# A four-layer gated block: the opening stage reordered by token halves, with statistics and table loads moved into the recurrence loop

## The diff under test

Convolution, projection and softplus run by halves of 512 tokens, on smaller tiles in a new order. VectorE scales the MLP's down weights and makes the product of state 0; GpSimd starts with state 1 when both halves of `du` are there. The first layernorm statistics are split into 2 tiles in the opening and 6 behind the second scan. The spreads of B and C start once the first half is stored. The expert tables are loaded within the loop, no longer from the opening. The places of the threaded work become tables. Cut to its core:

```diff
+GATES = ((3, 4, 5, 6, 8, 9), (1, 2, 4, 5, 7, 8), (1, 2, 4, 5, 7, 8), (1, 2, 4, 5, 7, 8))
+MAXES = (4, 3, 3)
+SHARES = (7, 6, 6)
+X1_AT = (11, 9, 9)
+X2_AT = (15, 13, 13, 14)
+TURNED = (None, 12, 12, 12)
...
+        sp_e = [arena[:, n * T:n * T + T].rearrange("p (c t) -> p c t", c=NC) for n in (8, 12)]
+        sp_w = [arena[:, n * T:n * T + T].rearrange("p (c t) -> p c t", c=NC) for n in (9, 13)]
... SyncE
-            sp.wait_ge(xd_stored, 32)
+            store_xd(0)
+            sp.wait_ge(xd_stored, 16)
             for g in range(2):
                 spread_b(g)
             for g in range(2 * DS):
+                if g == 2:
+                    store_xd(1)
+                if g + 2 == DS:
+                    sp.wait_ge(xd_stored, 32)
... GpSimd
-            power(0, NT, 1)
-            pool.wait_ge(ld_ffn, 64)
-            pool.wait_ge(dsg_ready, 1)
-            for rows, part_w in ((slice(0, P), slice(0, NI - 1)), (slice(0, LAST), slice(NI - 1, NI))):
-                scaled = down_w[rows, part_w, :]
-                pool.tensor_tensor(scaled, scaled, dsg[rows, :].unsqueeze(1).to_broadcast(list(scaled.shape)), ALU.mult)\
-                    .then_inc(down_w_ready, 1)
-            power(0, TB, 2)
+            power(0, TB, 1)
...
-            pool.wait_ge(du_ready, NC)
-            for g in range(STATES):
+            power(0, TB, 2)
+            pool.wait_ge(du_ready, 2 * NC)
+            for g in range(1, STATES):
                 times_b(g)
...
+            for g in range(2 * DS):
+                if g == 1:
+                    power(TB, NT - TB, 3)
... ScalarE, opening
+            conv_silu(0, 0)
+            copy_in(1, 0)
+            copy_in(1, 1)
+            conv_silu(0, 1)
+            copy_xd(0)
             act.wait_ge(ld_attn, 64)
             copy_qk(0)
+            conv_silu(1, 0)
             act.wait_ge(ld_small2, 16 * 7)
+            for c in range(NC):
+                sp_abs(0, c)
+            normed(xl, 0, 1, xl_ready)
+            conv_silu(1, 1)
             act.activation(gains[:, :], gains[:, :], ACT.Tanh).then_inc(gains_ready, 1)
+            for c in range(NC):
+                sp_exp(0, c)
             copy_xd(1)
             act.activation(A[:, :], A[:, :], ACT.Exp).then_inc(act_step, 1)
+            for c in range(NC):
+                sp_tanh(0, c)
...
+            copy_xlT(0)
+            softmax_exp(0)
+            (sp_abs(1), sp_relu(0), normalise(0), sp_exp(1), copy_attT(0),
+             sp_tanh(1), sp_ln(0), sp_relu(1), sp_ln(1), each for both chunks)
... ScalarE, loop
+            for g in range(B * UNITS):
+                decay(g)
+                if g == 2:
+                    normed(xl, 0, 2, xl2_ready)
+                    copy_x2T(0)
+                if g == UNITS:
+                    act.dma_start(wqp[:, :, :], ...)
+                    act.dma_start(keysT[:, :, :], ...)
+                if g == UNITS + 8:
+                    act.dma_start(e_down[:, :, :], ...)
+                if g == 2 * UNITS + 8:
+                    act.dma_start(e_up[:, :, :], ...)
... VectorE, opening
+            conv_half(0)
+            dve.wait_ge(ld_x, 16)
+            sums(front, front_step, 0, TB)
+            conv_half(1)
...
-            sums(front, front_step, 0, NT)
...
+            (sp_one(0), sp_rounded(0), sp_share(0), minimum of A)
+            normalise(0)
+            scale_down()
+            (sp_sum(0), sp_one(1), sp_rounded(1), sp_share(1), softplus(0))
+            attn.begin(0)
+            x1(0)
+            attn.end()
+            (sp_sum(1), softplus(1))
+            dve.wait_ge(b_loaded[0], 16)
+            for c in range(NC):
+                dve.tensor_tensor(dBu[:, 0, c], du[:, c, span(0)], bbc[:, 0, :], ALU.mult).then_inc(first_ready, 1)
... VectorE, loop
+            for g in range(B * UNITS):
+                scan(g)
+                if g == 1:
+                    sums(front, front_step, TB, NT - TB)
... TensorE, loop
+                if not more:
+                    turn_z(b - 1)
                 down_x2(b)
```

More of the change, by code:

```diff
@@ L175, in build @@
         spa_ready, spl_ready, spi_ready, a_ready = sem("spa_ready"), sem("spl_ready"), sem("spi_ready"), sem("a_ready")
+        spc_ready, spp_ready, sps_ready = (sem("sp%s_ready" % n) for n in "cps")
+        first_ready = sem("first_ready")
         delta_ready, du_ready = sem("delta_ready"), sem("du_ready")
@@ L221, in chunk, with turn_xl_ps, span, at @@
             return P if i < NI - 1 else LAST
-        def turn_ps(i):
+        def turn_xl_ps(i):
             return T_ps if i == 0 else mm_ps
+        def span(h):
+            return slice(h * HT, h * HT + HT)
+        def at(b, table, after=0):
+            return b * UNITS + table[b] + after
+        def part_of(h, c):
+            return h * NC + c + 1
+        def dt_out(h, c):
+            return ps[:, 2 * c, :] if h == 0 else ps[:, 6 + c, :]
         def kept(g):
@@ L268, in _, with store_xd @@
             sp.dma_start(down_w[0:LAST, NI - 1, :], io["down_wT"][full:INTER, :]).then_inc(ld_ffn, 16)
-            for h in range(2):
+            def store_xd(h):
                 sp.wait_ge(xd_ready, h + 1)
-                sp.dma_start(scratch[:, h * HT:h * HT + HT], xdbl[DR:XD, h * HT:h * HT + HT]).then_inc(xd_stored, 16)
+                sp.dma_start(scratch[:, span(h)], xdbl[DR:XD, span(h)]).then_inc(xd_stored, 16)
             def spread_b(g):
@@ L382, in times_c @@
                     .then_inc(hk_ready, 1)
-            pool.wait_ge(du_ready, NC)
-            for g in range(STATES):
+            power(0, TB, 2)
+            pool.wait_ge(du_ready, 2 * NC)
+            for g in range(1, STATES):
                 times_b(g)
[L387 to L399, removed]
+            for g in range(2 * DS):
+                if g == 1:
+                    power(TB, NT - TB, 3)
+                for b in range(B):
+                    if b < B - 1 and g == at(b, X1_AT) // NC + 1:
+                        power((b + 1) * TB, TB, b * 2 + 4)
+                    if g == min(at(b, X2_AT) // NC + 1, 2 * DS - 1):
+                        power(b * TB, TB, b * 2 + (5 if b < B - 1 else 4))
+                if kept(g):
+                    times_c(g)
+                if g + STATES < 2 * DS:
+                    times_b(g + STATES)
+            power(0, TB, 2 * B + 3)
+            power(TB, NT - TB, 2 * B + 4)
             all_added(pool, B)
@@ L411, in _, with copy_in @@
             act.dma_start(dt_w[:, :], io["dt_wT"]).then_inc(ld_xp, 16)
+            def copy_in(h, c):
+                act.wait_ge(in_ps, h * NC + c + 1)
+                act.copy(xpad[:, c, 2 * h:2 * h + 2, DC - 1:PAD],
+                         front_ps[:, c, span(h)].rearrange("p (b s) -> p b s", b=2)).then_inc(xpad_ready, 1)
             act.wait_ge(pads_ready, 1)
[L415 to L418, removed]
+            copy_in(0, 1)
             def normed(dst, i, n, signal):
@@ L459, in _, with sp_ln @@
+            def sp_ln(h, c):
+                act.wait_ge(spc_ready, part_of(h, c))
+                act.activation(sp_w[h][:, c, :], sp_w[h][:, c, :], ACT.Ln).then_inc(spl_ready, 1)
+            act.wait_ge(ld_small, 32)
+            conv_silu(0, 0)
[3 more added lines that the diff above has]
+            copy_xd(0)
             act.wait_ge(ld_attn, 64)
             copy_qk(0)
[L461 to L467, removed]
@@ L485, in _ @@
             for c in range(NC):
[L486 to L504, removed]
@@ L505, in _ @@
-            act.activation(A[:, :], A[:, :], ACT.Exp).then_inc(act_step, 1)
+                sp_tanh(0, c)
             act.wait_ge(act_step, 1)
             act.mul(A[:, :], A[:, :], -1.0).then_inc(act_step, 1)
-            normed(xl, 0, 2, xl2_ready)
-            copy_x2T(0)
+            copy_xlT(0)
+            softmax_exp(0)
+            for c in range(NC):
+                sp_abs(1, c)
+            for c in range(NC):
+                sp_relu(0, c)
+            normalise(0)
+            for c in range(NC):
+                sp_exp(1, c)
@@ L510, in _ @@
+            copy_attT(0)
+            for c in range(NC):
+                sp_tanh(1, c)
+            for c in range(NC):
+                sp_ln(0, c)
+            for c in range(NC):
+                sp_relu(1, c)
+            for c in range(NC):
+                sp_ln(1, c)
             act.wait_ge(a_ready, 1)
-            act.wait_ge(far_ready, NC)
-            act.wait_ge(xl2T_ready, 1)
+            act.wait_ge(spv_ready, NC)
+            act.wait_ge(xlT_ready, 1)
             def copy_zT(i):
@@ L517, in copy_zT, with decay @@
                 act.copy(zT[:, i], mm_ps).then_inc(zT_ready, 1)
-            def decay(b, k):
-                g = b * UNITS + k
+            def decay(g):
                 half, state, c = g // (DS * NC), g // NC % DS, g % NC
+                if state == 0 or state == DS:
+                    act.wait_ge(far_ready, part_of(half, c))
                 if g >= BANKS:
@@ L545, in save_y @@
```

(199 more changed lines are left out.)

111 lines of the change are left out of this document (65 added, 46 removed).

## The computation

```python
x = x + tanh(g_xattn[0]) * attention(layernorm(x), ctx)       # softmax(q k^T), mixes channels of x
x = x + tanh(g_ffn[0])   * gated_mlp(layernorm(x))            # 256 -> 704 -> 256
x = x + tanh(g_xattn[1]) * ssm(ctx, z=layernorm(x))           # below
x = x + tanh(g_ffn[1])   * product_key_experts(x)             # top-8 of 2048 experts, 4 heads

def ssm(ctx, z):
    u = silu(causal_conv4(in_proj(ctx)) + conv_b)             # 256 channels
    dt, Bm, Cm = split(x_proj(u), (8, 16, 16))
    delta = softplus(dt_proj(dt) + dt_b)
    A = -exp(A_log)                                           # 256 x 16
    h[t] = h[t-1] * exp(delta[t] * A) + (delta[t] * u[t]) * Bm[t]
    y[t] = sum over 16 states of h[t] * Cm[t]
    return (y + D * u) * silu(z)
```

## Where the time went without the edit

| | us |
|---|---|
| time, median of 3 runs (392.15 to 398.18) | 394.87 |
| the profiled execution's own time | 390.96 |
| its span | 389.2 |
| VectorE busy | 294.6 (76%) |
| GpSimd busy | 146.9 (38%) |
| ScalarE busy | 146.0 (38%) |
| TensorE busy | 317.7 (82%) |

### One profiled run, no edit

One profiled execution on the slowest core, in us unless ns is written; L12 is line 12 of the kernel. 1 busy time (PEld: TensorE's weight loads), 2 busy tenths in 40 slices (PEclk: granted clock), 3 DMA queues, 4 the chain that ended last, 5 costly groups with the idle time before them and its releaser, 6 DMA issues.

```text
span 389.2 us, 6247 instructions
## 1 busy us (share of the span) xinstructions
PE 317.7 (82%) x2216; PEld 259.6 (67%) x2216; DVE 294.6 (76%) x750; ACT 146.0 (38%) x258; POOL 146.9 (38%) x113
## 2 busy tenths in 40 slices
PE   5571659889997999697448879789959999999797
PEld 2221447667776977575346768678949889988695
DVE  3944677999998997999691997379957996699720
ACT  1449736636825771643522342012311142113100
POOL 5050279989988978897237000000000000000000
PEclk9695769999998999989966999989989999999999
DMA  7669204433343444232000010100210021002100
GB/s 203 230 241 370 77 25 148 158 126 113 114 141 117 115 132 131 97 104 54 0 0 2 1 42 2 40 2 3 67 42 3 0 67 40 0 0 68 42 2 27
DMA packets 21097, 30.62 MB, mean 79 GB/s; under 512 B 3096, under 2 KB 11376, under 8 KB 20816
## 3 DMA queue, kind: packets, MB, share of 16 engines
q1 hardware_dynamic: 17376, 25.11, 21.3%
q10 hardware_dynamic: 3456, 5.04, 3.8%
q0 software_dynamic: 240, 0.16, 0.2%
HBM read 25.97 MB, written 1.18 MB: 70 GB/s over the span
## 4 chain that ended last, share of the span: by engine, by line
PE 31%; DVE 15%; issue 3%; DMA 2%; SPq 2%; ACT 1%; POOL 1%; DVEq 0%; ACTq 0%; POOLq 0%
PE ps L1239 11%; PE ps L1219 7%; PE ps L1231 6%; PE ps L1206 3%; DVE sb_arena L958 2%; DMA sb_arena<-sb_arena 2%; SPq L304 2%; PE ps L1127 2%; PE ps L1192 1%; DVE sb_arena L860 1%; DVE sb_top L872 1%; DVE sb_topi L877 1%; DVE sb_arena L966 1%; DVE sb_eq L915 1%; DVE sb_eq L920 1%
## 5 line engine op out<-in xcount | busy, mean ns | idle before, releaser
L374 POOL TENSOR_TENSOR sb_arena<-sb_du,sb_arena 128x1024 f32<-128x1024 f32 x32 | 75.0, 2358 | 2.6 <-DVE sb_du L744 2.6
L1239 PE MATMUL ps<-sb_e_up,sb_arena 128*128 128x256 f32 x256 | 57.1, 382 | 1.2 <-DVE sb_arena L860 1.2
L1219 PE MATMUL ps<-sb_arena,sb_e_down 128*128 128x256 f32 x256 | 56.0, 380 | 0.7 <-ACT sb_du L611 0.7
L1239 PEld LDWEIGHTS ps<-sb_e_up,sb_arena 128*128 128x128 f32 x256 | 48.2, 190 | 8.1 <-DVE sb_arena L860 1.3
L1219 PEld LDWEIGHTS ps<-sb_arena,sb_e_down 128*128 128x128 f32 x256 | 48.6, 190 | 7.3 <-ACT sb_du L611 0.9
L529 ACT ACTIVATE ps<-sb_delta,sb_A 128x512 f32<-128x512 f32 x64 | 43.3, 688 | 16.3 <-DVE sb_arena L779 9.6
L766 DVE TENSOR_TENSOR_SCAN sb_arena<-ps,sb_arena 128x512 f32<-128x512 f32 x32 | 38.3, 1211 | 8.8 <-ACT ps L529 6.4
L381 POOL TENSOR_TENSOR sb_arena<-sb_arena 128x1024 f32<-128x1024 f32 x16 | 37.7, 2354 | 18.1 <-DVE sb_arena L766 18.0
L766 DVE TENSOR_TENSOR_SCAN ps<-ps,sb_arena 128x512 f32<-128x512 f32 x32 | 39.0, 1217 | 3.0 <-ACT ps L529 3.0
L860 DVE TENSOR_TENSOR sb_arena<-sb_arena,ps 128x2048 f32<-128x2048 f32 x8 | 18.3, 2287 | 29.8 <-PE ps L1231 29.8
L1094 PE MATMUL ps<-sb_ident,sb_arena 128*128 128x128 f32 x256 | 33.7, 283 | 7.6 <-DVE sb_arena L779 7.6
(11 more groups left out here) (143 smaller groups left out, 484.5 us busy)
## 6 DMA issues: line engine op xcount, KB each, us to landing
sb_arena<-bc_scratch SPq DMA_DIRECT2D x64, 256.0 KB, 3.5
sb_arena<-sb_arena SPq DMA_DIRECT2D x32, 96.0 KB, 2.2
sb_e_down<-e_downT ACTq DMA_DIRECT2D x1, 2048.0 KB, 9.5
sb_e_up<-e_up ACTq DMA_DIRECT2D x1, 2048.0 KB, 17.6
sb_x<-x SPq DMA_DIRECT2D x1, 1024.0 KB, 8.4
out<-sb_delta SPq DMA_DIRECT2D x8, 128.0 KB, 1.7
sb_gate_w<-gate_wT SPq DMA_DIRECT2D x1, 704.0 KB, 7.9
sb_up_w<-up_wT SPq DMA_DIRECT2D x1, 704.0 KB, 9.0
```

The source lines that it names most:

```text
L374: pool.tensor_tensor(dBu[:, slot], du[:, :, half * HT:half * HT + HT], bbc[:, slot, :].unsqueeze(1).to_broadcast([P, NC, HT]), ALU.mult).t ...
L1219: last = pe.matmul(ps[:, 5 + n % 2, r * S:r * S + S], e_down[:, k, row * NK:row * NK + NK], xnT[:, k, :], start=(k == 0), stop=(k == DK_F ...
L1239: last = pe.matmul(out_ps[s], GT[:, r, s * P:s * P + P], e_up[:, r, :], start=(r == 0), stop=(r == ROWS - 1))
```

## Timing with the edit

Run time went down by 2.6%.

| | before | after |
|---|---|---|
| time, median of 10 runs each (us) | 393.47 | 380.70 |
| lowest and highest (us) | 388.05 to 398.18 | 380.20 to 384.32 |
| ratio after to before, 95% interval | | 0.9744 [0.9697, 0.9791] |
| the profiled execution's own time (us) | 390.96 | 380.95 |
| its span (us) | 389.2 | 379.2 |

The kernel is faster, by about 10 us. The ratio leaves out four slow runs of the kernel before (381.35 us on average against 391.37 for its other six), which is why it says 10 us and the medians 12.8. The two profiled spans differ by 10.0 us as well, so they can be split by stage. The chain to follow is VectorE's 64 scans: one per unit, in fixed order.

What follows compares the result with a forecast made beforehand. The prediction took VectorE and GpSimd together to pace the recurrence, after a late-opening loop. About 8 us won in the opening less 3 given back, or 5 us, plus under 1 us at the loop's end, gave 389 us, range 382 to 395.

Steps and rivals of the forecast that it cites:

- The opening: Before the loop: starting the softplus chain on the first 512 tokens brings VectorE's first scan about 8 us earlier, near 48.5 us.
- the walk: ScalarE's new order in the opening, at old durations halved for half tiles: first exponentials near 25 us, first-half logarithms near 38.5.
- the wrong price for the table loads: Expert tables' transfers move from opening to loop, where the transfer share is about 0.4; spreads should still arrive in time.
- The weight scaling: GpSimd's 3.57 us of weight scaling had been in idle time, so moving it earns nothing by itself.
- VectorE and GpSimd as joint pacemakers: In the recurrence loop both set the pace, each busy 18 to 19 of every 20 us, without a wait to remove.
- The loop's give-back: Six statistics moved behind the second scan: about 2.7 us on VectorE, some 3 us of GpSimd root; 3 us given back.
- The loop's end: The earlier turn of the last residual gains under 1 us at the end of the loop.
- The way to be slower: In the loop, 4 MB of table loads delay the spreads, GpSimd waits some 10 us: 400 us; chance of slower 0.04.

## Review

### Why the prediction was right in direction and too small

The forecast was 389 us with a range of 382 to 395: an opening about 8 us shorter, 3 us given back in the loop, under 1 us won at the loop's end. Measured were 380.7 us, a ratio of 0.9744, about 10 us less than before. Where the forecast sums to just under 6 us, the traces sum to 10: 9.8 won in the opening, 5.4 given back in the loop, 3.3 won at its end and 2.4 behind it. So the gain was some 4 us larger than forecast. Most of the other 4 us that part 389 from 380.7 lie in the start of the count: 394.87 us, the median of three runs, where the runs behind the ratio average 391.4.

**The main cause is the opening's order by halves.** With the turn, the table loads, the statistics, the scaling and the first product all put back as before, and only this order and the places that go with it kept, the first scan started at 48.08 us instead of 56.25, the last one at 184.72 instead of 194.54, and the ratio to the kernel before was 0.9753 [0.9677, 0.9828]. The other parts add and take away about the same. On the way this lead is not constant: 8.2 us at the first scan, 11.5 at the third, where the kernel before waited 2.51 us for ScalarE, 9.0 at the 19th and 9.8 at the last. Which of the moved places in the loop gives and takes this stays open. What is new in the order is the softplus by halves and the sequence; the convolution and the projections ran by halves before too. The first two statistics and the earlier spreads went with it and were not tried apart, but GpSimd's first product waited for VectorE's last softplus product before and after, and not for a spread.

**The opening: right mechanism, 8 us forecast, 9.8 measured.** Walking ScalarE's new order with old durations put the first exponentials near 25 us, the first half's logarithms near 38.5, GpSimd's products near 48 and the first scan near 48.5. The exponentials ended at 22.9 us, the logarithms at 34.4, the products began at 43.14, and the scan started at 46.47: the walk was 2 to 5 us too long. That the error shrank from 5 us at the products to 2 at the scan is luck: VectorE's second half of the first product took 2.83 us and not the 0.69 of the first half.

The forecast also named the wrong price for the table loads: it looked at their transfers alone and not at their issue. With the loads put back in the opening ScalarE idled 2.08 us in issue and the first scan moved from 46.47 to 48.75; with the statistics put back in both cases (and in the second the turn, which lies at the loop's end), they moved it from 46.53 to 48.40. So about 2 of the 9.8 us hang on that move. In the kernel before ScalarE idled only 0.22 us in issue and then 2.25 us for TensorE (its copy at 25.81 us), so most of the issue could hide there; once ScalarE paces the opening, it shows. The Trainium skill, "DMA: Bandwidth & Descriptors", section "Rules for kernel authors", says that spreading transfers over engines brings no bandwidth and saves only the issue time on a sequencer; no run here tests the bandwidth; that issue time has a price is what this trace shows, with the 2.08 us of idle time.

The weight scaling was set down as earning nothing, since GpSimd did it in idle time. That held for the old order. With the scaling put back on GpSimd in the new order, two VectorE operations that ran beside it took 4.51 us instead of 1.29; moving it to VectorE saved an estimated 1.0 us (the first product started 0.59 us earlier, behind a first exponential 0.44 us later). The first product on VectorE cost an estimated 0.9 us (3.36 us from its start to the first scan instead of 2.45), so that the two shifts together earned nothing.

**VectorE and GpSimd as joint pacemakers: wrong.** The forecast read busy shares of 18 to 19 in 20 us as two bounds with no wait to remove. In the trace of before VectorE waits 9.4 us for ScalarE from the second scan to the last, 3.15 of it in one wait at the end, and GpSimd idles 18.1 us before its products by C, nearly all of it for VectorE's scans (17.8 us after the change). With its first product given back GpSimd held up no scan but the first. VectorE paces the loop, waiting for ScalarE here and there, and the start passed through in full on balance: in the kernel with the six statistics back in the opening, the first scan is 9.72 us and the 61st 9.88 us ahead of the kernel before.

**The loop's give-back: 3 us forecast, 5.4 measured.** Of these the moved statistics are about 4.1: with them back in the opening the sixth scan came 4.07 us earlier, at an unchanged first scan. The forecast priced the 2.7 us on VectorE (2.55 measured) and, side by side with it, some 3 us of GpSimd's root. It missed that in ScalarE's program a decay stands behind the layernorm that needs this root, 1.44 us more. Another 1.4 us is a longer wait of the 19th scan (2.60 us against 1.19 in a run of the same code up to there), with TensorE at a lower granted clock (0.67 against 1.00 between 80 and 84 us).

**The loop's end: under 1 us forecast, 3.3 measured.** This is the step that failed most. The forecast priced the earlier turn (TensorE's transposition of the third batch's z, put ahead of the last MLP's down product) by itself and not by the wait behind it. The trace of before already had the price: the 62nd of 64 scans waits 3.15 us, as its decay stands in ScalarE's program behind the copy of the turned z, and the turn stood behind 6.03 us of down product. With the turn put ahead the wait is gone, and from the 61st scan to the last it takes 5.85 us instead of 9.11. With the turn alone put back the wait was 4.79 us: there the down product took 7.67 us, at a mean granted clock of 0.78 against 1.00.

**The stage behind the loop: nothing forecast, 2.4 us measured.** Its code is the same, and the forecast had no term for it. Of the 2.4 us, 1.3 are the first query product, 5.32 us instead of 6.61, at a mean granted clock of 0.69 against 0.55 (197.6 to 202.9 us after, 205.2 to 211.8 before). From the first top-8 to the end the two kernels differ by 1.1 us (174.7 and 173.6 us), while two other kernels with the same experts took 177.6 (the turn, the loads and the statistics put back) and 173.5 (the statistics alone). What of the 2.4 us is the change's, and what falls to whichever run is looked at, stays open.

**The way to be slower did not come.** The 4.8 MB of table loads in the loop held up no scan: from the first scan on VectorE waited 8.8 us for ScalarE, in five waits, and not for GpSimd or a spread.

### What to carry to other kernels

Read who waits, not only who is busy: an engine at 18 of 20 us can still be the follower, and what paces the loop is the engine that waits least and that the others wait for. Price work moved into a loop by each program order that it enters, and ask of work in an engine's idle time what it will run beside in the new order. Look at the last units by themselves: 0.6 us of TensorE work behind 6 us of other work, with a copy ahead of the next unit's decay, cost 3.3 us, and the old trace showed it.

### What the runs showed of the hardware

VectorE's product of two SBUF operands took 0.69 us when it started 0.03 us ahead of GpSimd's product (43.11 and 43.14 us), and 2.83 us when it started 0.57 us behind it; GpSimd's three took 7.92 us instead of 6.97. Likewise a pair of VectorE operations, each on two SBUF operands, took 4.51 us in all beside GpSimd's weight scaling, and 1.29 where VectorE did the scaling itself. GpSimd's scaling took 4.46 us beside them, and 3.57 in the kernel before, with VectorE idle. The Trainium skill, "SBUF — State Buffer", section "Who interferes with whom", says that a VectorE instruction with two SBUF inputs contends with a GpSimd instruction that reads SBUF, and that the order of issue, not the shape of the operation, decides who blocks. These numbers agree, and they are why VectorE's share of the first product earned nothing, while its scaling of the weights earned an estimated 1.0 us.

TensorE's granted clock fell at different places in runs of the same code. Up to the last batch the kernel after and the one with only the third batch's turn put back are the same; their windows (length, busy us of PE, PEld, DVE, ACT and POOL with instructions, TensorE's granted clock, DMA share, GB/s), first of after, then of the other:

```profile
80.00:84.00 4.00, 2.41 (x8) 1.82 (x7) 3.71 (x9) 1.32 (x3) 4.00 (x3) 0.67 0.85 291
84.00:88.00 4.00, 4.00 (x19) 3.41 (x19) 2.74 (x4) 0.56 (x2) 3.67 (x6) 0.90 0.54 156
```

```profile
80.00:84.00 4.00, 2.41 (x14) 1.94 (x13) 3.71 (x9) 1.43 (x4) 4.00 (x3) 1.00 0.84 287
84.00:88.00 4.00, 4.00 (x28) 3.67 (x26) 2.79 (x4) 1.88 (x5) 3.67 (x6) 1.00 0.54 164
```

Both show TensorE 2.41 us busy in the first four, behind 3.23 of four in the stretch before, and yet one ran partly at 1.2 GHz (mean 0.67), the other at 2.4 (1.00). The trace lists 27 matrix products in the eight microseconds of the one and 42 in the other, and the 19th scan started at 89.37 and 88.02 us. What set the clock apart stays open.
